# Node stages of a graph network: two node tiles per product, one product for all GRU gates, unrolled loops

### What is the reference?

```python
messages = h @ W2.T + b2                  # per edge
agg = segment_sum(messages, dst)
gi = agg @ w_ih.T + b_ih
gh = node_features @ w_hh.T + b_hh
r = sigmoid(i_r + h_r)
z = sigmoid(i_z + h_z)
n = tanh(i_n + r * h_n)
out = (1.0 - z) * n + z * node_features

def gin_layer(x, src, dst, ew, w1, b1, w2, b2):   # hidden width 64, 128, 64
    agg = segment_sum(x[src] * ew[:, None], dst)
    h = relu((agg + x) @ w1 + b1)
    return h @ w2 + b2
```

### What does the change do?

Both functions are rewritten without hardware loops: all 26 units are written out, in an order of steps that interleaves units.

`mlp_nodes` turns two tiles (128 columns of `acc`) in one transpose straight from `acc`. For hidden width 64 the first weights are a 128x128 block-diagonal matrix and one product of 256 columns serves a unit; the second product takes two tiles at a time as well. For width 128 the two halves of the partitions are multiplied separately. The first bias is added by ScalarE with the Relu, the second by VectorE, which also does the last Relu; stores read `acc`.

`gru_nodes` folds the message weights W2 into w_ih once. It joins sums and features side by side, turns both with one transpose, and makes all gates of a tile with one product of 128 rows and 256 columns. The gate biases are three bfloat16 parts, put into PSUM by products with one row of ones; the bias of each edge is added by VectorE with the edge count. Sigmoid is written as 0.5 + 0.5 tanh(x/2), so ScalarE uses Copy and Tanh only.

```diff
--- before.py
+++ after.py
@@ -1256,217 +1256,320 @@
     chain.passed(3 * UNITS if by_source_degree else 1)
-def mlp_nodes(nc, mem, dram, tag, table, hidden, w1, w2, b2, last):
+def mlp_nodes(nc, mem, dram, tag, table, hidden, w1, b1, w2, b2, last):
     ctx = ExitStack()
+    PAIRS = UNIT // 2
+    wide = hidden > C
     with ctx:
         sb = lambda name, shape, dt=F32: ctx.enter_context(nc.sbuf_tensor(f"{tag}_{name}", shape, dt))
...
+        ps = lambda name, width: [ctx.enter_context(nc.psum_tensor(f"{tag}_{name}_ps{j}", [P, 512], F32))[:, 0:width] for j in range(2)]
+        w1_sb = sb("w1", [P, P])
+        w2_sb = sb("w2", [P, C if wide else P])
+        b1_sb = sb("b1", [P, 1])
+        b2_sb = sb("b2", [P, C])
+        h_turned = sb("h_turned", [P, 2, PAIRS * P])
+        inner = sb("inner", [P, 2, (2 if wide else 1) * PAIRS * P])
+        biased = sb("biased", [P, 2, UNIT, C])
+        turn_ps, out_ps = ps("turn", PAIRS * P), ps("out", UNIT * C)
+        inner_ps = [ps(f"inner{half}", PAIRS * P) for half in range(2 if wide else 1)]
         sem = mem.sems
...
+        weights, turned, copied, widened, rectified = sem["load"], sem["pe_done"], sem["act_done"], sem["pe_done2"], sem["act_done2"]
+        narrowed, acc_set, chain, stored = sem["pe_done3"], sem["dve_done"], sem["dve_chain"], sem["store"]
         block = ctx.enter_context(nc.Block())
         @block.sync
         def _(sp):
...
+            load_weights(sp, mem, [(w1_sb[:, :], w1), (w2_sb[:, :], w2), (b1_sb[:, :], b1), (b2_sb[:, :], b2.to_broadcast([P, C]))])
             if not last:
...
+                for u in range(UNITS):
+                    sp.wait_ge(acc_set.sem, acc_set.at(u + 1))
+                    sp.dma_start(unit_rows(table, u), mem.acc[:, unit_columns(u)].rearrange("p (t c) -> p t c", c=C)).then_inc(stored.sem, 16)
+                sp.wait_ge(stored.sem, stored.at(16 * UNITS))
+        @block.tensor
+        def _(pe):
+            def turn(u):
+                if u >= 2:
+                    pe.wait_ge(copied.sem, copied.at(u - 1))
+                for q in range(PAIRS):
+                    first = (u * PAIRS + q) * P
+                    ins = nc.tensor.transpose(turn_ps[u % 2][:, q * P:(q + 1) * P], mem.acc[:, first:first + P], mem.ident[:, :])
+                ins.then_inc(turned.sem, 1)
+            def widen(u):
+                pe.wait_ge(copied.sem, copied.at(u + 1))
+                if u >= 2:
+                    pe.wait_ge(rectified.sem, rectified.at(u - 1))
+                if wide:
+                    for half in range(2):
+                        lanes = slice(half * C, (half + 1) * C)
+                        ins = nc.tensor.matmul(inner_ps[half][u % 2], w1_sb[lanes, :], h_turned[lanes, u % 2, :], start=True, stop=True)
+                else:
+                    ins = nc.tensor.matmul(inner_ps[0][u % 2], w1_sb[:, :], h_turned[:, u % 2, :], start=True, stop=True)
+                ins.then_inc(widened.sem, 1)
+            def narrow(u):
+                pe.wait_ge(rectified.sem, rectified.at(u + 1))
+                if u >= 2:
+                    pe.wait_ge(acc_set.sem, acc_set.at(u - 1))
+                for q in range(PAIRS):
+                    if wide:
+                        for half in range(2):
+                            t = 2 * q + half
+                            ins = nc.tensor.matmul(out_ps[u % 2][:, t * C:(t + 1) * C],
+                                                   inner[:, u % 2, (half * PAIRS + q) * P:(half * PAIRS + q + 1) * P], w2_sb[:, :],
+                                                   start=True, stop=True)
+                    else:
+                        ins = nc.tensor.matmul(out_ps[u % 2][:, q * P:(q + 1) * P], inner[:, u % 2, q * P:(q + 1) * P], w2_sb[:, :],
+                                               start=True, stop=True)
+                ins.then_inc(narrowed.sem, 1)
+            pe.wait_ge(weights.sem, weights.at(64))
+            turn(0)
+            turn(1)
+            for u in range(UNITS):
+                widen(u)
+                if u:
+                    narrow(u - 1)
+                if u + 2 < UNITS:
+                    turn(u + 2)
+            narrow(UNITS - 1)
         @block.scalar
         def _(act):
...
+            def copy(u):
+                act.wait_ge(turned.sem, turned.at(u + 1))
+                if u >= 2:
+                    act.wait_ge(widened.sem, widened.at(u - 1))
+                nc.scalar.activation(h_turned[:, u % 2, :], turn_ps[u % 2], ACT.Copy).then_inc(copied.sem, 1)
+            def rectify(u):
+                act.wait_ge(widened.sem, widened.at(u + 1))
+                if u >= 2:
+                    act.wait_ge(narrowed.sem, narrowed.at(u - 1))
+                for half in range(2 if wide else 1):
+                    ins = nc.scalar.activation(inner[:, u % 2, half * PAIRS * P:(half + 1) * PAIRS * P], inner_ps[half][u % 2], ACT.Relu,
+                                               bias=b1_sb[:, 0:1])
+                ins.then_inc(rectified.sem, 1)
+            act.wait_ge(weights.sem, weights.at(64))
+            copy(0)
+            for u in range(UNITS):
+                if u + 1 < UNITS:
+                    copy(u + 1)
+                rectify(u)
         @block.vector
         def _(dve):
...
+            dve.wait_ge(weights.sem, weights.at(64))
+            for u in range(UNITS):
+                dve.wait_ge(narrowed.sem, narrowed.at(u + 1))
+                if u >= 2:
+                    dve.wait_ge(acc_set.sem, acc_set.at(u - 1))
+                nc.vector.tensor_tensor(biased[:, u % 2, :, :], out_ps[u % 2].rearrange("p (t c) -> p t c", c=C),
+                                        bc(b2_sb[:, :], 1, UNIT), ALU.add).then_inc(chain.sem, 1)
+                dve.wait_ge(chain.sem, chain.at(u + 1))
+                now, then = biased[:, u % 2, :, :].rearrange("p t c -> p (t c)"), mem.acc[:, unit_columns(u)]
+                if last:
+                    nc.vector.tensor_tensor(then, now, mem.xs[:, unit_columns(u)], ALU.add).then_inc(acc_set.sem, 1)
+                else:
+                    nc.vector.tensor_scalar(then, now, 0.0, None, ALU.max).then_inc(acc_set.sem, 1)
+    weights.passed(64)
+    for signal in (turned, copied, widened, rectified, narrowed, acc_set, chain):
+        signal.passed(UNITS)
+    if not last:
+        stored.passed(16 * UNITS)
+def gru_nodes(nc, mem, dram, tag="gru"):
+    ctx = ExitStack()
+    W = C + 1
+    G = 4 * C
+    with ctx:
+        sb = lambda name, shape, dt=F32: ctx.enter_context(nc.sbuf_tensor(f"{tag}_{name}", shape, dt))
+        w2_sb = sb("w2", [C, C])
+        b2_sb = sb("b2", [C, 1])
+        b2_all = sb("b2_all", [C, P])
+        wi_sb = sb("wi", [C, 3 * C])
+        b_in = sb("b_in", [1, 3 * C])
+        b_hid = sb("b_hid", [1, 3 * C])
+        w_all = sb("w_all", [P, G])
+        per_edge = sb("per_edge", [P, 3 * C])
+        bias = sb("bias", [1, 2, G])
+        left = sb("left", [1, 2, G])
+        bias_h = sb("bias_h", [1, SPLIT, 2, G], BF16)
+        ones_h = sb("ones_h", [1, P], BF16)
+        both = sb("both", [P, 2, UNIT, 2 * C])
+        turned_sb = sb("turned", [P, 2, UNIT * P])
+        gates = sb("gates", [P, 2, UNIT, 3 * C])
+        opened_sb = sb("opened", [P, 2, UNIT, 2 * C])
+        mix = sb("mix", [P, 2, UNIT, C])
+        fresh = sb("fresh", [P, 2, UNIT, C])
+        away = sb("away", [P, 2, UNIT, C])
+        turn_ps = [ctx.enter_context(nc.psum_tensor(f"{tag}_turn_ps{j}", [P, UNIT * P], F32)) for j in range(2)]
+        gate_ps = [ctx.enter_context(nc.psum_tensor(f"{tag}_gate_ps{j}", [P, UNIT, G], F32)) for j in range(2)]
+        set_ps = ctx.enter_context(nc.psum_tensor(f"{tag}_set_ps", [P, 512], F32))
+        sem = mem.sems
+        weights, ready, folded, joined, turned, copied = (sem["load"], sem["made"], sem["pe_done3"], sem["act_done"], sem["pe_done"],
+                                                          sem["act_done2"])
+        gated, counted, opened, mixed, squashed = sem["pe_done2"], sem["dve_done"], sem["act_done3"], sem["dve_done2"], sem["act_done4"]
+        acc_set, chain = sem["dve_done3"], sem["dve_chain"]
+        block = ctx.enter_context(nc.Block())
+        @block.sync
+        def _(sp):
+            load_weights(sp, mem, [(w2_sb[:, :], dram["w2_msg_t"]), (b2_sb[:, :], dram["b2_msg"]), (wi_sb[:, :], dram["w_ih"]),
+                                   (b_in[:, :], dram["b_ih"]), (b_hid[:, :], dram["b_hh"]), (w_all[C:P, :], dram["w_hh"])])
         @block.tensor
         def _(pe):
...
-def gru_nodes(nc, mem, dram, tag="gru"):
...
+            def turn(u):
+                pe.wait_ge(joined.sem, joined.at(u + 1))
+                if u >= 2:
+                    pe.wait_ge(copied.sem, copied.at(u - 1))
+                for t in range(UNIT):
+                    ins = nc.tensor.transpose(turn_ps[u % 2][:, t * P:(t + 1) * P], both[:, u % 2, t, :], mem.ident[:, :])
+                ins.then_inc(turned.sem, 1)
```

(199 more changed lines are left out.)

59 lines of the change are left out of this document (2 added, 57 removed).

### What did one profiled run look like?

How to read it: one execution, slowest core, us unless ns; L and a number is a source line. 1 busy time by engine, 2 the same in 40 slices (tenths; PEclk the granted TensorE clock), 3 DMA queues, 4 the chain that set the end, 5 groups by cost and what they waited for, 6 DMA issues and landing times. The chain is left out here.

```text
span 17117.9 us, 229962 instructions
## 1 busy us (share of the span) xinstructions
PE 9359.8 (55%) x45475; PEld 8106.7 (47%) x45476; DVE 7735.7 (45%) x31963; ACT 2341.5 (14%) x5227; POOL 11284.6 (66%) x11857
## 2 busy tenths in 40 slices
PE   3333344333368888854444543333633336688886
PEld 2333343333367777744444433333433334577775
DVE  6333334333343333236666523333233333688888
ACT  0000000000012222220000000000100000466665
POOL 0777765777747777527777457777377774477774
PEclk9555556555567787655555555555555555555555
DMA  2111112111111111101111111111111110222221
GB/s 92 26 26 26 26 23 84 26 26 26 26 31 39 39 39 39 28 17 26 26 26 26 20 25 26 26 26 26 20 26 26 26 26 14 56 66 65 65 65 47
DMA packets 606228, 599.11 MB, mean 35 GB/s; under 512 B 305344, under 2 KB 374769, under 8 KB 605880
## 3 DMA queue, kind: packets, MB, share of 16 engines
q0 software_dynamic: 379152, 418.55, 12.7%
q1 hardware_dynamic: 226728, 176.37, 3.3%
HBM read 516.20 MB, written 77.83 MB: 35 GB/s over the span
## 5 line engine op out<-in xcount | busy, mean ns | idle before, releaser
L713 POOL DMA_INDIRECT gin_rows<-node_table,gin_index_now x4992 | 4753.7, 952 | 2451.3 <-issue 1520.3
L789 PE MATMUL gin_ps<-gin_rows,gin_onehot 128*128 x10560 | 2586.6, 427 | 3714.1 <-DMA gin_rows<-node_table,gin_index_now 3704.1
L789 PEld LDWEIGHTS gin_ps<-gin_rows,gin_onehot 128*128 128x128 f32 x10560 | 2350.5, 328 | 3963.8 <-issue 3963.6
L713 POOL DMA_INDIRECT rel_rows<-relation_table,rel_index_now x3328 | 3161.9, 950 | 1584.8 <-issue 1013.6
L789 PE MATMUL rel_ps<-rel_rows,rel_onehot 128*128 x7040 | 1722.6, 427 | 2572.0 <-DMA rel_rows<-relation_table,rel_index_now 2567.9
L789 PEld LDWEIGHTS rel_ps<-rel_rows,rel_onehot 128*128 128x128 f32 x7040 | 1566.4, 328 | 2728.2 <-issue 2728.1
L672 DVE TENSOR_TENSOR acc<-acc,gin_ps 128x64 f32 x5280 | 1140.0, 216 | 3593.5 <-PE gin_ps L789 3584.0
L621 POOL DMA_INDIRECT msgp_rows<-message_table,msgp_index_now x1764 | 1667.4, 945 | 707.2 <-issue 690.2
L1640 POOL DMA_INDIRECT sheaf_rows<-sheaf_table,sheaf_index_now x1760 | 1699.1, 965 | 554.0 <-issue 522.7
L672 DVE TENSOR_TENSOR acc<-acc,rel_ps 128x64 f32 x3520 | 765.1, 217 | 2766.7 <-PE rel_ps L789 2757.9
L683 DVE TENSOR_SCALAR gin_onehot<-iota,gin_drel_now,gin_weight_now 128x128 f32<-128x128 f32 x5280 | 1825.1, 351 | 0.0
(11 more groups left out here) (354 smaller groups left out, 13821.2 us busy)
## 6 DMA issues: line engine op xcount, KB each, us to landing
gin_rows<-node_table,gin_index_now POOLq DMA_INDIRECT x4992, 2.4
sheaf_places<-places SPq DMA_DIRECT2D x110, 512.0 KB
relation_table<-rel_table SPq DMA_DIRECT2D x52, 1024.0 KB, 4.2
rel_rows<-relation_table,rel_index_now POOLq DMA_INDIRECT x3328, 2.4
msgp_features<-in_features SPq DMA_DIRECT2D x1764, 16.0 KB
msgp_rows<-message_table,msgp_index_now POOLq DMA_INDIRECT x1764
sheaf_rows<-sheaf_table,sheaf_index_now POOLq DMA_INDIRECT x1760
node_table<-mlp_staged SPq DMA_DIRECT2D x52, 128.0 KB, 2.0
```

The costliest lines, as they stand in the source:

```text
L713: nc.gpsimd.indirect_dma_start(out=rows[:, slot * C:(slot + 1) * C], out_offset=None, in_=table, in_offset=bass.IndirectOffsetOnAxis(ap=in ...
L789: ins = nc.tensor.matmul(ps[j % RING][:, u * C:(u + 1) * C], onehot[:, k, :], rows[:, bass.ds(slots[k], C)], start=True, stop=True)
```

### How fast was the old version?

| | before |
|---|---|
| time, median of three runs | 17133.83 us (17129.18 to 17140.87) |
| the profiled execution: its own time | 17119.74 us |
| its span | 17117.9 us |
| TensorE matmul busy | 9359.8 us (55%) |
| TensorE weight load busy | 8106.7 us (47%) |
| VectorE busy | 7735.7 us (45%) |
| ScalarE busy | 2341.5 us (14%) |
| GpSimd busy | 11284.6 us (66%) |

### What was predicted before the run?

TensorE's summed work per unit, at granted clock 0.50, was taken to bound the four stages; savings of about 250 us (GIN) and 165 us (GRU), 415 us off 17134, gave 16720 us, range 16670 to 16790 eight times in ten.

### What happened to the run time?

The kernel now needs 3.2% less time.

The changed kernel takes 16582.42 us (median of four runs, 16577.74 to 16596.62) against 17134.03 us before (median of four): a ratio of 0.9679, 95% interval 0.9662 to 0.9696, so 551.6 us less. The profiled execution after has a span of 16594.8 us, 523.1 us less than the one before.

The account below looks back on a forecast made before the run.

Parts of the forecast that it names:

- Where the time would come from: The four stages, 868 us in all, are blocks nothing overlaps, so what they lose comes off the kernel's end.
- That TensorE's work per unit sets the stages: In all four stages TensorE is the busiest engine, so its work summed per unit gives each stage's time.
- That the granted clock stays at 0.50: In all four stages the granted clock was 0.50 before the change and was expected to stay there.
- the 2.35 that were forecast: Width-64 GIN unit: 2.1 us of TensorE work, 2.35 with waits; 70 us a stage, two stages from 328 to 140.
- The width-128 stage: GIN stage of width 128: 0.43 + 1.7 + 1.7 = 3.85 us a unit, 110 us instead of 174.
- The other side: Written-out code starves engines, or two-deep buffers make units wait for whole chains: 17200 us; slower by over 0.2%: chance 0.02.
- the forecast of 415 us saved: Whole kernel: about 250 us saved in the GIN stages and 165 in the GRU, off 17134 us.
- the forecast 6.9: GRU stage, TensorE work per unit: transposes 0.86, float32 products 3.4, one-row bias products 2.6, making 6.9 us.
- the set-up and the tail: GRU stage: longer set-up and the tail, 22 us on top of 180 us for 26 units.
- the forecast 202: GRU stage: about 202 us instead of 366.6, saving 165.
- the half-clock sum: All four stages: TensorE's work summed at granted clock 0.50, saving 415 us and giving 16720 us.

### Why the direction was right and the size too small

The main cause of the 551.6 us: the changed kernel keeps TensorE fed, by doing a step of one unit while another unit's result is copied, and gives it fewer and fuller products. In the width-64 GIN stages the full TensorE clock came with the two together and with neither alone. The four stages (the GRU stage and three GIN stages, of 26 units each) fell from 869.4 to 337.7 us.

- **Where the time would come from: right.** The prediction put the gain wholly inside the four stages, each a block that nothing overlaps. The stages lost 531.7 us and the profiled span 523.1 us.
- **That TensorE's work per unit sets the stages: right for the GIN stages and for the GRU at half clock.** In the middle of the second and third GIN stages TensorE is busy for every microsecond (70 of 70 and 20 of 20 us). That needed the interleaved order: with the same products in sequence the width-64 stages took 109.9 and 107.4 us in place of 40.1 and 37.1, and the GRU 311.1 us in place of 161.7. In the full-clock stretches of the GRU TensorE also waits for the other engines: with bias products of 128 rows in place of one the clock was full through the middle of that stage, and TensorE busy for 85.22 of 100 us.
- **That the granted clock stays at 0.50: wrong, and this is the step that failed.** (The granted clock is the share of TensorE's full clock: 0.50 is 1.2 GHz, 1.00 is 2.4 GHz.) The forecast summed all TensorE work at half clock. It was argued from the third GIN stage of before, where TensorE was busy for 150.58 of 154.4 us at 0.50. Those products used 64 or 65 rows, the bias product one. In the changed width-64 stages TensorE ran at half clock for its first 7 us and at 1.00 from then on, and a unit takes 1.10 us in place of the 2.35 that were forecast. The two stages took 77 us together, not 140. The GRU ran at a mean clock of 0.71 and took 161.7 us, not 202.
- **What the clock hung on.** In the GRU, bias products of 128 rows in place of one, with the same columns in the same order, took the mean from 0.71 to 0.93 and the stage from 161.7 to 127.6 us; in three other runs with one-row bias products it took 156.5 to 161.2 us. In the width-128 stage, where TensorE is as gapless as in the others, the clock stayed at 0.50 with widening products (those with the first weights) of 64 rows. With the same columns over 128 rows, and zeros as the weights of half of them, it went to 1.00 and the stage from 98.8 to 60.9 us. That the rows did it there too is likely but not shown apart: the wider products also stopped overlapping. In the GIN stages, full rows with two pauses of about 0.5 us a unit gave 0.50, and gapless work on one tile at a time, with widening products of 64 rows, gave 0.50 (129.8 to 132.0 us a stage).
- **The width-128 stage: clock right, one term too big.** 110 us were forecast, 98.8 measured. Its two 64-row products were priced one behind the other at 1.7 us; they overlap, so a unit takes 3.48 us, not 3.85, which is 10 of the 11 us over 26 units.
- **The other side: no sign of it.** It was feared that the written-out code would starve the engines, or that two buffers would leave each unit to wait for its whole chain. Neither is seen: a width-64 unit of 1.10 us is all TensorE work. What waiting for the whole chain would have cost shows where the GRU's steps were put in sequence: 311.1 us for the stage.

Summed, the forecast of 415 us saved missed 40 us in the GRU, 63 us in the width-64 stages and 11 us in the width-128 stage: 114 of the 117 us by which the stages' own saving exceeds it. The clock's share can be estimated. In the width-64 stages a unit took 2.14 us while the clock was still half and 1.10 us after, and about 23 units of each stage came after, so the clock gave about 23 x 1.04 x 2 = 48 us of the 63. Most of the rest is the 0.2 us a unit that the forecast had added for waits (2.35 against 2.14). In the GRU a unit at half clock took 7.23 us, more than the forecast 6.9, and the set-up and the tail about 16 us, less than the 22 allowed. At half clock throughout, that gives an estimate of 26 x 7.23 + 16 = 204 us, close to the forecast 202 because the two errors nearly cancel; the 42 us down to 161.7 are the clock's.

The Trainium skill, "TensorE: Matmul & The Clock Gate", Part 1, says that the clock is gated by how busy TensorE has been and names 1.2 and 2.4 GHz as its two states. The trace agrees in the two levels, 0.50 and 1.00, and in the 0.50 of the GIN stages with pauses. Busy time as the profile counts it doesn't tell the stages apart here: 70 of 70 us busy at 0.50 in the width-128 stage, and 40 of 40 at 1.00 once its products were padded. In both padded runs only one operand holds zeros: the weights in the width-128 stage, the bias side in the GRU, where the other operand is ones in all rows. Zeros in both were not run.

### What carries over to other kernels?

- Read the granted clock of the stage beside TensorE's busy share. Where it is 0.50 though TensorE never pauses, look at how many rows its products use; filling them with zeros took 38 us off one stage of 99 and 34 us off another of 162. The time of the whole kernel did not resolve either gain (ratios 0.9660 and 0.9664 to the kernel before, against 0.9679 for the change, with intervals that overlap), and the two were not run together.
- Price a rewrite of a TensorE-bound stage at both clock levels, and give each a chance. Here the half-clock sum gave the right direction and a saving a quarter too small.
- Pairing two tiles in a product and interleaving the units shouldn't be judged one at a time: pairing alone left the first GIN stage at 110 us, interleaving alone at 132, and together they made it 40, from 174.

### What did the runs show of the hardware?

- Two float32 products of 64 rows on opposite halves of the partitions overlapped. In the timeline of the changed kernel's width-128 stage four records of 256 columns take 1.23 us (the second line is the next unit, 3.48 us later); in the run with the GIN steps in sequence, at the same clock of 0.50, two records of 256 columns on all 128 rows take 1.22 us.

```profile
11799.67 1.23 PE L1308 MATMUL mlp_inner_ps<-mlp_h_turned,mlp_w 64*128 64x256 f32 x4
...
11803.15 1.23 PE L1308 MATMUL mlp_inner_ps<-mlp_h_turned,mlp_w 64*128 64x256 f32 x4
```

  The Trainium skill, "TensorE: Matmul & The Clock Gate", Part 3, says that products in different row groups of the array run at the same time; the trace agrees, 1.23 against 1.22 us.
- Padding those products with zeros gave up this overlap (at full clock four records of 256 columns take 1.03 us there, two such records of the width-64 stages 0.60) and still won, as the clock doubled: 60.9 against 98.8 us.
- Rows of zeros were enough for the full clock: with 127 zero rows on the bias side of the GRU's bias products, the clock was 1.00 throughout the middle 100 us of that stage; with products of one row it swung between 0.50 and 1.00.
- The clock stayed at 1.00 in those 100 us although TensorE was busy for only 85.22 of them.
